# Keeping three images of x on chip in a group-norm and attention block: residual in place, value ring of four places, 512 KB transfers

### What is the reference?

```python
h = group_norm(x, w, b)                                # 8 groups of 32 channels
q, k, v = jnp.split(jnp.einsum('oc,bchw->bohw', qkv_w, h), 3, axis=1)
attn = jnp.einsum('bnc,bcm->bnm', q, k) * C ** (-0.5)  # 1024 x 1024 for an image
attn = jax.nn.softmax(attn, axis=-1)
out = jnp.einsum('bnm,bmc->bnc', attn, v)
proj = jnp.einsum('oc,bchw->bohw', proj_w, out) + proj_b[None, :, None, None]
return x + proj
```

### Which lines change?

Images 0, 1 and 2 of x get a place each in `x_kept` and stay there until the residual is added in place and stored from there. Image 1 is normed from its place into that of image 2, ahead of image 2's load; image 2 is normed into `x_apart`, which holds one tile of 1024 pixels, so its second tile is scaled a step after its first. Image 3 is loaded in halves into places that are free by then, normed in place in half tiles, and read a second time at the end. The value ring has 4 places in place of 7, so two of an image's four value products move into the next image's steps. The products of the next image's first half move from steps 6 and 7 to 4 and 5, and the scaling from step 4 to step 2. The diff, cut to its core:

```diff
-MEAN_STEP = 2
+STATS_STEP = 0
+SCALE_STEP = 2
-VALUE_RING = 7
...
-        x_sb = sb("x_sb", [P, CT, N])
+        x_kept = sb("x_kept", [P, B - 1, CT, N])
+        x_apart = sb("x_apart", [P, CT, BANK])
+        x_sb = x_kept[:, 0]
...
-        val_hi = sb("val_hi", [P, VALUE_RING, 2, C], F32R)
-        val_lo = sb("val_lo", [P, VALUE_RING, 2, C], F32R)
+        val_hi = sb("val_hi", [P, QB, 2, C], F32R)
+        val_lo = sb("val_lo", [P, QB, 2, C], F32R)
...
-        y = sb("y", [P, HALVES, CT, BANK])
...
+        def x_part(c, t, half):
+
+            if c < B - 1:
+                return x_kept[:, c, t, half * BANK:(half + 1) * BANK]
+            return x_apart[:, t] if half == 0 else x_kept[:, 0, t, 0:BANK]
+
+        def norm_pieces(c, t):
+
+            if c == 1:
+                return [(slice(0, N), x_kept[:, 1, t], x_kept[:, 2, t])]
+            if c == 2:
+                return [(slice(0, N), x_kept[:, 2, t], x_apart[:].rearrange("p t n -> p (t n)"))]
+            return [(slice(half * BANK, (half + 1) * BANK), x_part(c, t, half), x_part(c, t, half))
+                    for half in range(HALVES)]
+
+        def tiles_done(c, t):
+
+            return CT * c + (t + 1) * (HALVES if c == B - 1 else 1)
+
+        def x_half_at(c, half):
+
+            if c < B - 1:
+                return x_kept[:, c, :, half * BANK:(half + 1) * BANK]
+            return x_apart[:] if half == 0 else x_kept[:, 0, :, 0:BANK]
+
+        def y_half(half):
+            c, part = divmod(half, HALVES)
+            if c < B - 1:
+                return x_half_at(c, part)
+            return x_kept[:, 0, :, BANK:N] if part == 0 else x_kept[:, 0, :, 0:BANK]
...
         def tasks_of(g):
-            if g >= BLOCKS:
+            b, i = divmod(g, KB)
+            if b == 0:
+                second_half = [("mix", 0, t, 1) for t in range(CT)]
+                values = [("val", 0, quarter) for quarter in range(QB)]
+                next_first_half = [("mix", 1, t, 0) for t in range(CT)]
+                return [[*second_half, *values[:-1], *next_first_half, values[-1]][i]]
+            if b == B:
+                return [("val", B - 1, QB - 1)] if i == 0 else []
+            if b > B:
                 return []
-            b, i = divmod(g, KB)
-            second_half = [("mix", b, t, 1) for t in range(CT)]
-            values = [("val", b, quarter) for quarter in range(QB)]
+            behind = [("val", b - 1, 2), ("val", b - 1, 3)] if b > 1 else []
+            ahead = [("mix", b + 1, 0, 0), ("mix", b + 1, 1, 0), ("val", b, 0), ("val", b, 1)]
             if b + 1 == B:
-
-                product = [*second_half, None, None, *values][i]
-                return [product] if product else []
-            next_first_half = [("mix", b + 1, t, 0) for t in range(CT)]
-            product = [*second_half, *values, *next_first_half][i]
-            if b == 0:
-                product = [*second_half, *values[:-1], *next_first_half, values[-1]][i]
-            return [product]
-
-        def ends_image(g, steps):
-
-
-            return g < BLOCKS - KB and g % KB >= KB - steps
...
+                ahead = [None, ("val", b, 0), ("val", b, 1), ("val", b, 2)]
+            product = [behind[0:1], behind[1:2] + [("mix", b, 0, 1)], [("mix", b, 1, 1)], [], *([task] for task in ahead)][i]
+            return [task for task in product if task]
...
         def scale_step(b, t):
 
-            return norm_step(b) + 2 if b else 1 + t
+            return SCALE_STEP + (t if b == 1 else 0) if b else 1 + t
...
+        THIRD_IMAGE = {5: 0, 7: 1}
+        FOURTH_IMAGE = {13: 0, 15: 1}
+        LAST_AGAIN = {22: 0, 26: 1}
...
-                sp.wait_ge(y_ready, CT * half + t + 1)
-                sp.dma_start(out_half[half // HALVES, half % HALVES, :, t], y[:, half % 2, t]
-                             ).then_inc(stored[half % 2][t], DMA_INC)
+            def store(half):
+                sp.wait_ge(y_ready, CT * (half + 1))
+                sp.dma_start(out_half[half // HALVES, half % HALVES], y_half(half)).then_inc(stored[half % 2], DMA_INC)
...
             def norm_high(c, t):
 
-                act.wait_ge(normed, CT * (c - 1) + t + 1)
-                nc.scalar.copy(h_hi[:, c % 2, t], x_of(c)[:, t]).then_inc(h_hi_ready, 1)
+                act.wait_ge(normed, tiles_done(c, t) - CT)
+                for cols, _, place in norm_pieces(c, t):
+                    nc.scalar.copy(h_hi[:, c % 2, t, cols], place).then_inc(h_hi_ready, 1)
...
             def scale(c, t):
                 dve.wait_ge(shift_ready, c)
-                nc.vector.tensor_scalar(x_of(c)[:, t], x_of(c)[:, t], gain[:, t:t + 1], shift[:, t:t + 1],
-                                        ALU.mult, ALU.add).then_inc(normed, 1)
+                if c == 2 and t > 0:
+                    dve.wait_ge(h_ready, tiles_done(c, t - 1))
+                for _, piece, place in norm_pieces(c, t):
+                    nc.vector.tensor_scalar(place, piece, gain[:, t:t + 1], shift[:, t:t + 1],
+                                            ALU.mult, ALU.add).then_inc(normed, 1)
...
-                if b > 0 and b + 1 < B and i == norm_step(b):
+                if b > 0 and b + 1 < B and i == STATS_STEP + CT - 1:
                     group_stats(b + 1)
...
-                if ends_image(g, 1):
-                    drain_tasks(g)
...
-                if ends_image(g, 2):
-                    invert_sum(g)
...
-                    if b > 0 and i == scale_step(b, 0):
-                        for t in range(CT):
+                    for t in range(CT):
+                        if b > 0 and i == scale_step(b, t):
                             scale(b + 1, t)
...
-                if not ends_image(g, 1):
-                    drain_tasks(g)
+                drain_tasks(g)
```

More of the change, by code:

```diff
@@ L118, in attention_block, with y_at @@
         row_inv = sb("row_inv", [P, 2])
-        x_second = y[:].rearrange("p h t n -> p (h t n)").rearrange("p (t n) -> p t n", t=CT)
-        def x_of(c):
-            return x_second if c == 1 else x_sb
+        def x_part(c, t, half):
[20 more added lines that the diff above has]
+            return x_kept[:, 0, :, BANK:N] if part == 0 else x_kept[:, 0, :, 0:BANK]
+        def y_at(half, t):
+            return y_half(half)[:, t]
         ps_scores = ps("ps_scores", [P, 2, N])
@@ L136, in attention_block @@
         first_loaded = [sem(f"first_loaded_{t}") for t in range(CT)]
-        x_loaded = {c: [sem(f"x_loaded_{c}_{t}") for t in range(CT)] for c in range(1, B)}
+        tile_loaded = {c: [sem(f"tile_loaded_{c}_{t}") for t in range(CT)] for c in range(1, B - 1)}
+        half_loaded = [sem(f"half_loaded_{h}") for h in range(HALVES)]
         qk_loaded = sem("qk_loaded")
@@ L141, in attention_block @@
         vectors_loaded = sem("vectors_loaded")
-        again_loaded = [[sem(f"again_loaded_{h}_{t}") for t in range(CT)] for h in range(HALVES)]
-        stored = [[sem(f"stored_{h}_{t}") for t in range(CT)] for h in range(HALVES)]
+        again_loaded = [sem(f"again_loaded_{h}") for h in range(HALVES)]
+        stored = [sem(f"stored_{h}") for h in range(HALVES)]
         last_stored = sem("last_stored")
@@ L207, in tasks_of @@
         def tasks_of(g):
-            if g >= BLOCKS:
+            b, i = divmod(g, KB)
[7 more added lines that the diff above has]
+            if b > B:
                 return []
-            b, i = divmod(g, KB)
-            second_half = [("mix", b, t, 1) for t in range(CT)]
-            values = [("val", b, quarter) for quarter in range(QB)]
+            behind = [("val", b - 1, 2), ("val", b - 1, 3)] if b > 1 else []
+            ahead = [("mix", b + 1, 0, 0), ("mix", b + 1, 1, 0), ("val", b, 0), ("val", b, 1)]
             if b + 1 == B:
-                product = [*second_half, None, None, *values][i]
-                return [product] if product else []
-            next_first_half = [("mix", b + 1, t, 0) for t in range(CT)]
-            product = [*second_half, *values, *next_first_half][i]
-            if b == 0:
-                product = [*second_half, *values[:-1], *next_first_half, values[-1]][i]
-            return [product]
-        def ends_image(g, steps):
-            return g < BLOCKS - KB and g % KB >= KB - steps
[L228 to L235, removed]
+                ahead = [None, ("val", b, 0), ("val", b, 1), ("val", b, 2)]
+            product = [behind[0:1], behind[1:2] + [("mix", b, 0, 1)], [("mix", b, 1, 1)], [], *([task] for task in ahead)][i]
+            return [task for task in product if task]
         def scale_step(b, t):
-            return norm_step(b) + 2 if b else 1 + t
+            return SCALE_STEP + (t if b == 1 else 0) if b else 1 + t
         high_step = scale_step
+        STEPS = BLOCKS + PV_LAG
         PROLOGUE = [("mix", 0, t, 0) for t in range(CT)]
-        order = PROLOGUE + [task for g in range(BLOCKS) for task in tasks_of(g)]
+        order = PROLOGUE + [task for g in range(STEPS) for task in tasks_of(g)]
```

(101 more changed lines are left out.)

### What does the profiler show before the change?

How to read it: one execution, slowest core, us unless ns; L and a number is a source line. 1 busy time by engine, 2 the same in 40 slices (tenths; PEclk the granted TensorE clock), 3 DMA queues, 4 the chain that set the end, 5 groups by cost and what they waited for, 6 DMA issues and landing times.

```text
span 240.8 us, 3777 instructions; the slowest of 8 cores (236.7 to 240.8 us)
## 1 busy us (share of the span) xinstructions
PE 233.6 (97%) x1128; PEld 197.3 (82%) x1128; DVE 173.9 (72%) x266; ACT 133.4 (55%) x180; POOL 18.0 (7%) x17
## 2 busy tenths in 40 slices
PE   5799999999999999999999999999999999999995
PEld 5676888888888888888888888888888888888885
DVE  1748897878877875989777975989556956977411
ACT  2154578998556626584566626484565566554100
POOL 0010016564000000000000000000000000000000
PEclk9999999999999999999999999999999999999999
DMA  4930036855564323287655224174555455556451
GB/s 117 285 122 0 3 88 174 241 122 117 134 154 110 75 64 125 49 231 233 186 130 133 62 60 145 33 228 91 157 134 131 102 130 144 131 120 174 135 171 47
DMA packets 25571, 30.65 MB, mean 127 GB/s; under 512 B 2896, under 2 KB 20560, under 8 KB 25552
## 3 DMA queue, kind: packets, MB, share of 16 engines
q1 hardware_dynamic: 25408, 30.42, 47.6%
q10 hardware_dynamic: 144, 0.00, 0.0%
HBM read 9.44 MB, written 4.19 MB: 57 GB/s over the span
## 4 chain that ended last, share of the span: by engine, by line
PE 94%; DMA 4%; SPq 0%; issue 0%; DVE 0%; DVEq 0%
PE ps_scores L768 14%; PE ps_scores L769 14%; PE ps_scores L770 14%; PE ps_out L769 10%; PE ps_out L768 10%; PE ps_out L770 10%; PE ps_task L768 6%; PE ps_task L770 6%; PE ps_task L769 6%; DMA flipped<-qkv_w 4%; PE ps_scores L878 2%; PE ps_out L878 1%; PE ps_task L784 1%; SPq L298 0%; DVE y L672 0%
## 5 line engine op out<-in xcount | busy, mean ns | idle before, releaser
L457 ACT ACTIVATE probs<-ps_scores,neg_max 128x1024 f32<-128x1024 f32 x32 | 35.8, 1118 | 41.9 <-DVE neg_max L639 41.4
L639 DVE TENSOR_REDUCE neg_max<-ps_scores 128x1 f32<-128x1024 f32 x32 | 39.0, 1219 | 24.3 <-PE ps_scores L770 24.3
L467 ACT ACTIVATE probs<-probs,row_inv 128x1024 f32<-128x1024 f32 x32 | 37.0, 1156 | 26.9 <-DVE row_inv L644 26.9
L768 PE MATMUL ps_scores<-h_hi,mix_hi 128*128 128x512 f32 x128 | 49.9, 390 | 0.1
L769 PE MATMUL ps_scores<-h_lo,mix_hi 128*128 128x512 f32 x128 | 49.9, 390 | 0.0
L770 PE MATMUL ps_scores<-h_hi,mix_lo 128*128 128x512 f32 x128 | 49.8, 389 | 0.0
L769 PE MATMUL ps_out<-pT_lo,val_hi 128*128 128x512 f32 (+1 forms) x112 | 42.9, 383 | 0.0
L768 PE MATMUL ps_out<-pT_hi,val_hi 128*128 128x512 f32 (+1 forms) x112 | 42.8, 382 | 0.0
L770 PE MATMUL ps_out<-pT_hi,val_lo 128*128 128x512 f32 (+1 forms) x112 | 42.7, 381 | 0.0
L662 DVE STREAM_TRANSPOSE flipped<-probs 128x1024 f32<-128x1024 f32 x32 | 39.5, 1234 | 0.4 <-ACT probs L467 0.4
L423 ACT CAST pT_hi<-moved 128x1024 fp32r<-128x1024 f32 x32 | 33.0, 1037 | 4.9 <-DMA moved<-flipped 3.8
(11 more groups left out here) (93 smaller groups left out, 278.0 us busy)
## 6 DMA issues: line engine op xcount, KB each, us to landing
moved<-flipped SPq DMA_DIRECT2D x128, 128.0 KB, 2.7
y<-x SPq DMA_DIRECT2D x16, 256.0 KB, 3.4
out<-y SPq DMA_DIRECT2D x15, 256.0 KB, 3.1
x_sb<-x SPq DMA_DIRECT2D x6, 512.0 KB, 4.7
y<-x SPq DMA_DIRECT2D x2, 512.0 KB, 11.3
flipped<-qkv_w SPq DMA_DIRECT2D x1, 512.0 KB, 10.2
moved<-projT_w SPq DMA_DIRECT2D x1, 256.0 KB, 10.4
flipped<-qkv_w SPq DMA_DIRECT2D x1, 256.0 KB, 10.1
```

The lines of the kernel that those rows point to most:

```text
L457: nc.scalar.activation(probs[:, s].rearrange("p (d j a) -> p d j a", d=QUARTERS, a=Q), by_quarter, ACT.Exp, bias=neg_max[:, s:s + 1], accu ...
L467: nc.scalar.mul(probs[:, s], probs[:, s], row_inv[:, s:s + 1]).then_inc(scaled, 1)
L639: nc.vector.tensor_reduce(neg_max[:, g % 2:g % 2 + 1], ps_scores[:, g % 2], AX_X, ALU.max, negate=True).then_inc(max_ready, 1)
L768: nc.tensor.matmul(dst, w_hi, m_hi, start=start, stop=False)
```

### How long did it take before?

| | |
|---|---|
| time | 242.47 us, median of 2 runs (242.03 to 242.91) |
| profiled execution | 242.44 us; span of its slowest core 240.8 us, of the others 236.7 to 239.7 us |
| TensorE matmul / weight load busy | 233.6 us (97%) / 197.3 us (82%) |
| VectorE, ScalarE, GpSimd busy | 173.9 us (72%), 133.4 us (55%), 18.0 us (7%) |
| granted TensorE clock | 1.0 in every slice of the span |
| TensorE waits in the whole span | 2.4 us on a VectorE constant, 1.4 us and 0.6 us on loads, all at the start |
| chain that ended last | PE 94%, DMA 4% |
| mean of one, VectorE | maximum 1219 ns, transpose 1234 ns, low part of the probabilities 1192 ns |
| mean of one, ScalarE | exp 1118 ns, row scaling 1156 ns, high part of the probabilities 1037 ns |
| HBM read, written | 9.44 MB, 4.19 MB |
| DMA packets' time | 47.6% of 16 engines |
| second reads `y<-x`, 256 KB | 16, 3.4 us each to landing |
| stores `out<-y`, 256 KB | 15, 3.1 us each |
| loads `x_sb<-x`, 512 KB | 6, 4.7 us each |

### Faster or slower?

The kernel now needs 6.4% more time.

The changed kernel takes 256.53 us (median of 11 runs, 255.53 to 257.95), the kernel before 240.99 us (median of 10 runs, 240.38 to 242.91). The ratio is 1.064, with a 95% interval of 1.060 to 1.067: 15.5 us slower. The profiled execution took 257.95 us; its slowest core spans 256.4 us.

What follows compares the result with a forecast made beforehand. The prediction took TensorE to bound the kernel, so time could only come from new waits: 242.5 + 6.5 (image 2's low parts) + 3.5 (residual in step 4, image 3's norm) = 252.5 us, between 247.5 and 256.

Steps and rivals of the forecast that it cites:

- TensorE bounds the kernel, and second reads, transfers and ring are off its path: Whole step: TensorE starts a matmul every 0.227 us, 6.80 us without idle; removed reads, wider transfers, shorter ring change nothing.
- When VectorE is ready: After step 2's maximum: image 2's last low part at 18.8 us; image 3's low parts 12.4, residual 17.3.
- How long TensorE waits: TensorE arrives at 12.3 us and waits 6.5 for image 2's low parts; step 4's value chunk waits 3.5 for the residual.
- Sum: 242.5 + 6.5 + 3.5 = 252.5 us: Whole kernel: 242.5 us plus waits of 6.5 us (image 2's norm) and 3.5 us (image 3's) gives 252.5 us.
- VectorE and ScalarE run these steps with less lag: Strongest other side, in the norm steps: each wait shrinks to under 1 us, 243.5 us; chance of within 2% 0.10.
- The base: The 242.5 us to which the forecast added its two waits.

### Why was the prediction right in its direction and too low?

The prediction was 252.5 us with a range of 247.5 to 256; measured were 256.5, just outside of it. The main cause of the 15.5 us is the new order of the steps. The norm of the next image, and the mixing products that need it, come two steps earlier, so that the norm's low parts stand ahead of the residual in VectorE's fixed order, and image 2's second tile is scaled a step after its first. VectorE's results came late for that: TensorE stood 7.1 us for image 2's low parts, 0.8 us for image 3's and 3.3 us for the residual behind them, and after the two long waits it worked at half clock, which cost another 4.2 us. With the steps of the kernel before put back, and the memory part of the change left in (but image 2 normed in its own place, so that its residual adds the normed x), the kernel took 243.0 us, 0.55% above the kernel before.

- **TensorE bounds the kernel, and second reads, transfers and ring are off its path.** Right but for 1.3 us. 3.15 MB fewer were read from HBM and no time came of it; with the old steps the memory part cost 1.3 us, and by that trace 0.8 us of it are a product that waits for image 3's norm in half tiles. No run changed that form alone.
- **When VectorE is ready.** Right to 0.2 us. Counted from the maximum of step 2, image 2's second tile was forecast for 18.8 us and came at 18.8; in image 2 the low parts were forecast for 12.4 and came at 12.6, and the residual for 17.3 and came at 17.4 (134.03 to 151.44). The sum held here because each engine's order is fixed and each term had a row of its own.
- **How long TensorE waits.** 6.5 us were forecast and 7.1 came; in image 2, 3.5 were forecast and 0.8 + 3.3 came. What was waited for was right and TensorE's arrival was not: the sum let TensorE start the product of the scaling step when VectorE took the maximum, but it had started 0.4 us earlier in image 1 (69.55 against 69.91) and 0.3 us earlier in image 2 (133.76 against 134.03), and it took another 0.15 us from the end of the low parts to its first matmul. So the 0.8 us at image 3's product came out as nothing. Together the waits were 11.2 us where 10.0 were forecast, 1.2 of the 5.5 us that the forecast difference fell short.
- **"Sum: 242.5 + 6.5 + 3.5 = 252.5 us."** This is the step that failed: a wait was priced at its length, and the slow matmuls behind it at nothing. After the two waits the granted clock was 0.50 and matmuls started every 0.43 us instead of 0.227, which cost 2.5 and 1.7 us on the slowest core. With unread matmuls inside the waits, and nothing else changed, the clock stayed at 1.00 behind them and the ratio fell from 1.064 to 1.044. With this term the sum would have been 252.5 + 4.2 = 256.7 us; that this is so near to 256.5 is luck, as the base was 1.5 us too high and the waits were 1.2 us too short.
- **"VectorE and ScalarE run these steps with less lag": 243.5 us.** It did not happen, as every term of the lag took what it had taken in the kernel before: the maximum 1220 ns against 1219, the transpose 1235 against 1234, the row scaling 1156 in both, the cast of the probabilities 1037 in both.
- **The base.** It was 242.5 us from two runs; ten runs give 241.0. This hid 1.5 us of the miss: the time was 4.0 us too low, but the difference was forecast as 10.0 and measured as 15.5, 5.5 us more.

Two further runs show that the waits hang together. Where the product waits less, the chunk behind it waits for the late residual, so taking away one wait moves most of the loss: with only the products a step later the kernel took 259.6 us, TensorE now waiting 8.2 and 4.0 us for the residual. And with both tiles of image 2 scaled in one step, in the image's own place, it took 254.2 us: the first wait fell from 7.1 to 0.3 and 3.3 us, but the slow stretch behind it cost 2.9 us on the slowest core, where the one behind the long wait had cost 2.5.

### What carries over to other kernels?

Where one engine is busy without a gap, as TensorE is here, the place of a helper's work in its fixed order can count for more than its amount: here VectorE's busy time stayed at 174 us and the kernel lost 6.4%. For each buffer or result that the busy engine needs, add up from the rows when it is ready and compare that with the step in which it is asked for; two places that hang on the same late queue have to be moved together. Waits of 7.1 and 3.3 us on TensorE cost 4.2 us more than their length here, so price such a wait with the slow matmuls behind it, and on eight cores with those of the core that gets the worst of it.

### What did the runs show of the hardware?

- **The half clock begins inside the wait and lasts differently long.** In the wait of 7.1 us the clock was at 1.00 until 87 us and at 0.52 in the microsecond from there on, and the first matmul starts only at 88.86. The slow matmuls behind this wait cost 2.5 us on the slowest core and 1.9 to 2.9 us over the eight cores of the same execution; waits of 3.3 us cost 1.7 us there and, in the run with both tiles scaled in one step, 2.9 us on one core and 1.7 us on another for the same wait in the same execution. Even 1.9 us of idleness, coming shortly after one of 0.65 us, was followed by the half clock on two cores and by the full clock on the other six; the run with the old steps, with 0.6 us as the only recorded wait in its images, kept 0.998 to 1.000.
- **The distance of matmuls.** At the half clock 128x512 float32r matmuls start every 0.427 us, at the full clock every 0.227 us. The Trainium skill ("TensorE: Matmul & The Clock Gate", Wait — 56ns, not 53.3ns?) has 426.7 ns and 215.7 ns for 512 columns. The first agrees; for the second the measurement, 11 ns more, decides here. By the page's figures the slow stretches would have cost 12 x 0.211 + 9 x 0.211 = 4.4 us, an estimate from the page and the count of slow matmuls; 4.2 were read.
- **512 KB transfers did not slow the small ones.** A store of 512 KB took 3.6 us to land where one of 256 KB took 3.1, and the 128 KB moves took 2.6 us where they took 2.7 before (medians of the profiled executions).
